# Row sums on TensorE for a quarter of the chunks, and batch-major scaling, in a matmul normalised by row sums

### What does this kernel compute?

```
r_inputs: (1024, 12500) float32, uniform in 0..1;  embeddings: (12500, 64) float32

out = jnp.matmul(inputs, embeddings)               # (1024, 64)
s = jnp.sum(inputs, axis=-1, keepdims=True)        # (1024, 1)
return jnp.where(s > 0, out / s, jnp.zeros_like(out))
```

### Which lines change?

The 98 chunks are now loaded as 22 tiles of four, three of two and four of one; the last tile has 96 rows in place of 128, so 32 rows of padding go. In each tile of four, TensorE sums the last chunk itself, by four matmuls with 32 columns of ones, each over 256 batch columns and into 32 partitions of its own of `sum_ps`; VectorE adds the other three chunks, in one instruction a tile up to tile 16, and one chunk at a time from tile 17. After the last chunk the products come before the sums. ScalarE copies `acc` to SBUF, and TensorE transposes it in 128x128 blocks so that the batch lies on partitions; the sums are turned once, on 256 columns in place of 512, and the reciprocal and the predicate are 128x8, broadcast over 64 features. The predicate moves from GpSimd to VectorE. The host reorders the output accordingly.

```diff
-BODY = 21
-SINGLES = 14
+BODY = 22
+WIDE = 17
+SIZES = [CHUNK_TILE] * BODY + [2] * 3 + [1] * 4
+LAST_ROWS = 96
 SLOTS = 9
...
-        body_sum = sb("body_sum", [P, C, BATCH])
+        wide_sum = sb("wide_sum", [P, ADDED, BATCH])
         tail_sum = sb("tail_sum", [P, BATCH])
-        ones = sb("ones", [P, DIM])
-        sums = sb("sums", [P, HALF])
-        turned = sb("turned", [P, HALF])
+        ones = sb("ones", [P, QUAD])
+        ident = sb("ident", [P, P])
+        turned = sb("turned", [P, BLOCKS * QUAD])
         inverse = sb("inverse", [P, BLOCKS])
-        factor = sb("factor", [P, HALF])
-        positive = sb("positive", [P, HALF], u32)
-        scaled = sb("scaled", [P, HALF])
-        result = sb("result", [P, HALF])
-
-        acc = ctx.enter_context(nc.psum_tensor("acc", [P, HALF], fp32))
-        sum_ps = ctx.enter_context(nc.psum_tensor("sum_ps", [P, HALF], fp32))
+        positive = sb("positive", [P, BLOCKS], u32)
+        acc_sb = sb("acc_sb", [P, HALF])
+        scaled = sb("scaled", [P, BLOCKS, DIM])
+        result = sb("result", [P, BLOCKS, DIM])
+
+        acc = ps("acc", [P, HALF])
+        sum_ps = ps("sum_ps", [P, 512])[:, 0:BLOCKS * QUAD]
+        flip = [ps(f"flip{f}", [P, 512])[:, 0:HALF // 2] for f in range(2)]
 
...
+        def rows_of(n):
+            return LAST_ROWS if n == LAST else P
+
+
+
+        def summed_by_pe(n):
+            if n < BODY:
+                return C - 1
+            return 1 if n in (BODY + 1, BODY + 2) else None
+
+        def added(n):
+            return [c for c in range(SIZES[n]) if c != summed_by_pe(n)] if n != LAST else []
+
+
...
             for n in range(TILES):
                 if n >= SLOTS:
-                    wait_slot_free(sp, n)
-                if n < BODY:
-                    rows = packed[n * C * P:(n + 1) * C * P, :]
-                    sp.dma_start(slot(n)[:], rows.rearrange("(p c) w -> p c w", c=C)
-                                 ).then_inc(landed[n % SLOTS], 16)
-                else:
-                    at = BODY_ROWS + (n - BODY) * P
-                    sp.dma_start(slot(n)[:, 0, :], packed[at:at + P, :]).then_inc(landed[n % SLOTS], 16)
+                    sp.wait_ge(multiplied, n - SLOTS + 1)
+                    wait_added(sp, n - SLOTS)
+                at, k, size = P * sum(SIZES[:n]), rows_of(n), SIZES[n]
+                sp.dma_start(slot(n)[0:k, 0:size, :],
+                             packed[at:at + k * size, :].rearrange("(p c) w -> p c w", c=size)
+                             ).then_inc(landed[n % SLOTS], 16)
...
         @block.tensor
         def _(pe):
-            def multiply(n, c, first, last):
+            def multiply(n, c):
+                k = rows_of(n)
                 for h in range(2):
-                    mm = nc.tensor.matmul(acc[DIM * h:DIM * (h + 1), :], slot(n)[:, c, BATCH:WIDTH],
-                                          slot(n)[:, c, HALF * h:HALF * (h + 1)], start=first, stop=last)
+                    mm = nc.tensor.matmul(acc[DIM * h:DIM * (h + 1), :], slot(n)[0:k, c, BATCH:WIDTH],
+                                          slot(n)[0:k, c, HALF * h:HALF * (h + 1)],
+                                          start=n == 0 and c == 0, stop=n == LAST)
                 return mm
 
-            def sum_rows(x, first, last):
-                for h in range(2):
-                    mm = nc.tensor.matmul(sum_ps[DIM * h:DIM * (h + 1), :], ones[:],
-                                          x[:, HALF * h:HALF * (h + 1)], start=first, stop=last)
+            def sum_rows(x, first=False, last=False):
+                k = x.shape[0]
+                by_group = x.rearrange("p (h u g i) -> p g u h i", h=2, g=GROUPS, i=QUAD)
+                for g in range(GROUPS):
+                    mm = nc.tensor.matmul(sum_ps[QUAD * g:QUAD * (g + 1), :], ones[0:k], by_group[:, g],
+                                          start=first, stop=last)
                 return mm
 
+            pe.wait_ge(ones_ready, 1)
             for n in range(LAST):
                 wait_landed(pe, n)
-                for c in range(chunks(n)):
-                    mm = multiply(n, c, n == 0 and c == 0, False)
+                for c in range(SIZES[n]):
+                    mm = multiply(n, c)
+                c = summed_by_pe(n)
+                if c is not None:
+                    mm = sum_rows(slot(n)[:, c, 0:BATCH], first=n == 0)
                 mm.then_inc(multiplied, 1)
                 if n == FLUSH_AFTER:
-                    pe.wait_ge(ones_ready, 1)
-                    pe.wait_ge(body_added, body_count(BODY - 1))
-                    for c in range(C):
-                        sum_rows(body_sum[:, c, :], c == 0, False)
+                    pe.wait_ge(wide_added, wide_count(WIDE - 1))
+                    for c in range(ADDED):
+                        sum_rows(wide_sum[:, c, :])
             pe.wait_ge(tail_added, tail_count(LAST - 1))
-            sum_rows(tail_sum[:], False, False)
+            sum_rows(tail_sum[:])
             wait_landed(pe, LAST)
-            sum_rows(slot(LAST)[:, 0, 0:BATCH], False, True).then_inc(sums_ready, 1)
-            multiply(LAST, 0, False, True).then_inc(product_ready, 1)
+            multiply(LAST, 0).then_inc(product_ready, 1)
+            sum_rows(slot(LAST)[0:LAST_ROWS, 0, 0:BATCH], last=True).then_inc(sums_ready, 1)
+            pe.wait_ge(ident_ready, 1)
+            for f in range(2):
+                pe.wait_ge(acc_copied, f + 1)
+                for u in range(2):
+                    at = P * (2 * f + u)
+                    mm = nc.tensor.transpose(flip[f][:, P * u:P * (u + 1)], acc_sb[:, at:at + P], ident[:])
+                mm.then_inc(flipped, 1)
 
         @block.vector
         def _(dve):
-            for n in range(1, BODY):
+            for n in range(1, WIDE):
                 if n == 1:
                     wait_landed(dve, 0)
+                else:
+                    dve.wait_ge(wide_added, wide_count(n - 1))
                 wait_landed(dve, n)
-                for h in range(2):
-                    g = slice(2 * h, 2 * h + 2)
-                    if n > 1:
-                        dve.wait_ge(body_added, body_count(n - 1) - 1 + h)
-                    before = slot(0)[:, g, 0:BATCH] if n == 1 else body_sum[:, g, :]
-                    nc.vector.tensor_tensor(body_sum[:, g, :], before, slot(n)[:, g, 0:BATCH],
-                                            ALU.add).then_inc(body_added, 1)
-            for n in range(BODY + 1, LAST):
-                if n == BODY + 1:
-                    wait_landed(dve, BODY)
-                else:
-                    dve.wait_ge(tail_added, tail_count(n - 1))
+                before = slot(0)[:, 0:ADDED, 0:BATCH] if n == 1 else wide_sum[:]
+                nc.vector.tensor_tensor(wide_sum[:], before, slot(n)[:, 0:ADDED, 0:BATCH],
+                                        ALU.add).then_inc(wide_added, 1)
+            done = 0
+            for n in range(WIDE, LAST):
                 wait_landed(dve, n)
-                before = slot(BODY)[:, 0, 0:BATCH] if n == BODY + 1 else tail_sum[:]
-                nc.vector.tensor_tensor(tail_sum[:], before, slot(n)[:, 0, 0:BATCH],
-                                        ALU.add).then_inc(tail_added, 1)
+                for c in added(n):
+                    if n == WIDE and c == 0:
+                        continue
+                    if done:
+                        dve.wait_ge(tail_added, done)
+                    before = tail_sum[:] if done else slot(WIDE)[:, 0, 0:BATCH]
+                    nc.vector.tensor_tensor(tail_sum[:], before, slot(n)[:, c, 0:BATCH],
+                                            ALU.add).then_inc(tail_added, 1)
+                    done += 1
+
 
 
             dve.wait_ge(sums_ready, 1)
-            nc.vector.transpose(turned[:], sum_ps[:]).then_inc(sums_turned, 1)
+            nc.vector.transpose(turned[:], sum_ps).then_inc(sums_turned, 1)
             dve.wait_ge(sums_turned, 1)
-            nc.vector.reciprocal(inverse[:], turned[:].rearrange("p (j q) -> p j q", q=QUAD)[:, :, 0]
-                                 ).then_inc(inverse_ready, 1)
-            dve.wait_ge(inverse_ready, 1)
-            nc.vector.transpose(factor[:].rearrange("p (j q) -> p j q", q=QUAD),
-                                inverse[:].unsqueeze(2).broadcast_to((P, BLOCKS, QUAD))
-                                ).then_inc(factor_ready, 1)
-            dve.wait_ge(factor_ready, 1)
-            dve.wait_ge(product_ready, 1)
-            parts = [slice(0, HALF // 2), slice(HALF // 2, HALF)]
-            for b in parts:
-                nc.vector.tensor_tensor(scaled[:, b], acc[:, b], factor[:, b], ALU.mult).then_inc(scaled_ready, 1)
+            sums = turned[:].rearrange("p (j q) -> p j q", q=QUAD)[:, :, 0]
+            nc.vector.reciprocal(inverse[:], sums).then_inc(scale_ready, 1)
+            nc.vector.tensor_scalar(positive[:], sums, 0.0, None, ALU.is_gt).then_inc(scale_ready, 1)
+
```

(51 more changed lines are left out.)

32 lines of the change are left out of this document (19 added, 13 removed).

### What did one profiled run look like?

How to read it: one execution, slowest core, us unless ns; L and a number is a source line. 1 busy time by engine, 2 the same in 40 slices (tenths; PEclk the granted TensorE clock), 3 DMA queues, 4 the chain that set the end, 5 groups by cost and what they waited for, 6 DMA issues and landing times.

```text
span 141.2 us, 1024 instructions
## 1 busy us (share of the span) xinstructions
PE 96.0 (68%) x416; PEld 28.2 (20%) x416; DVE 107.7 (76%) x59; ACT 1.9 (1%) x2; POOL 2.3 (2%) x7
## 2 busy tenths in 40 slices
PE   0029957856856955955955965865875779999750
PEld 0003311311311311311221221221221133332110
DVE  0000789889878988988987987987988979999762
ACT  3000000000000000000000000000000000000010
POOL 2000000000000000000000000000000000000021
PEclk9999999999999999999999999999999999999997
DMA  5999999999999999999999999999999999999102
GB/s 148 409 439 429 439 424 429 439 419 439 419 439 419 429 434 429 429 419 439 419 434 429 434 429 409 444 424 434 424 429 434 391 410 411 404 413 391 48 0 74
DMA packets 5333, 54.91 MB, mean 389 GB/s; under 512 B 593, under 2 KB 849, under 8 KB 2641
## 3 DMA queue, kind: packets, MB, share of 16 engines
q1 hardware_dynamic: 5184, 54.72, 92.1%
q10 hardware_dynamic: 144, 0.13, 0.3%
HBM read 54.59 MB, written 0.26 MB: 388 GB/s over the span
## 4 chain that ended last, share of the span: by engine, by line
issue 96%; POOLq 1%; POOL 0%; DVE 0%; DVEq 0%
POOLq L32 1%; DVE result L186 0%; POOL result L198 0%; DVEq L32 0%; POOL ones L197 0%; DVEq L185 0%; POOLq L215 0%; POOLq L200 0%
## 5 line engine op out<-in xcount | busy, mean ns | idle before, releaser
L118 PE MATMUL acc<-ring 128*64 128x512 f32 x392 | 91.0, 608 | 39.3 <-DMA ring<-in_packed_dram 39.3
L155 DVE TENSOR_TENSOR body_sum<-body_sum,ring 128x2048 f32<-128x2048 f32 x38 | 85.4, 2288 | 13.3 <-DMA ring<-in_packed_dram 13.3
L118 PEld LDWEIGHTS acc<-ring 128*64 128x64 f32 x392 | 26.6, 139 | 102.5 <-DMA ring<-in_packed_dram 59.4
L155 DVE TENSOR_TENSOR body_sum<-ring 128x2048 f32<-128x2048 f32 x2 | 4.5, 2288 | 15.1 <-DMA ring<-in_packed_dram 15.1
L164 DVE TENSOR_TENSOR tail_sum<-tail_sum,ring 128x1024 f32<-128x1024 f32 x11 | 13.5, 1225 | 0.4
L200 POOL TENSOR_SCALAR positive<-sums 128x512 uint32<-128x512 f32 x1 | 1.5, 1491 | 135.3 <-ACT sums L191 135.3
L124 PE MATMUL sum_ps<-body_sum,ones 128*64 128x512 f32 x16 | 3.6, 592 | 0.0
L191 ACT COPY sums<-sum_ps 128x512 f32<-128x512 f32 x1 | 0.6, 585 | 134.0 <-DVE turned L169 134.0
L169 DVE STREAM_TRANSPOSE turned<-sum_ps 128x512 f32<-128x512 f32 x1 | 0.7, 717 | 2.0 <-PE sum_ps L124 2.0
L124 PEld LDWEIGHTS sum_ps<-body_sum,ones 128*64 128x64 f32 x16 | 1.1, 137 | 2.3 <-issue 2.3
L124 PE MATMUL sum_ps<-tail_sum,ones 128*64 128x512 f32 x4 | 1.1, 618 | 0.7 <-DVE tail_sum L164 0.7
(11 more groups left out here) (4 smaller groups left out, 0.4 us busy)
## 6 DMA issues: line engine op xcount, KB each, us to landing
ring<-in_packed_dram SPq DMA_DIRECT2D x21, 2176.0 KB, 42.2
ring<-in_packed_dram SPq DMA_DIRECT2D x14, 544.0 KB, 13.5
out_dram<-result SPq DMA_DIRECT2D x1, 128.0 KB, 1.8
out_dram<-result ACTq DMA_DIRECT2D x1, 128.0 KB, 1.8
```

What stands on the lines that cost most here:

```text
L118: mm = nc.tensor.matmul(acc[DIM * h:DIM * (h + 1), :], slot(n)[:, c, BATCH:WIDTH], slot(n)[:, c, HALF * h:HALF * (h + 1)], start=first, st ...
L155: nc.vector.tensor_tensor(body_sum[:, g, :], before, slot(n)[:, g, 0:BATCH], ALU.add).then_inc(body_added, 1)
```

### What were the times without the change?

| | |
|---|---|
| median of 3 runs | 143.05 us (142.93 to 143.24) |
| profiled execution, its own time | 143.04 us |
| its span in the trace | 141.2 us |
| granted TensorE clock, mean | 0.995 |
| TensorE matmul busy | 96.0 us (68%), 416 instructions |
| TensorE weight loads busy | 28.2 us (20%) |
| VectorE busy | 107.7 us (76%), 59 instructions |
| ScalarE, GpSimd busy | 1.9 us, 2.3 us |
| HBM read | 54.59 MB |
| load queue | 5184 packets, 54.72 MB, 92.1% of 16 engines' span |

### Faster or slower?

Change in run time: -0.84%.

The kernel takes 141.96 us (median of 4 runs, 141.56 to 142.04) against 143.11 us before: ratio 0.9916, 95% interval 0.9904 to 0.9927, so 1.15 us, or 0.8 percent, faster. (The kernel before is at 143.05 us with three executions and at 143.11 us with four; timed again beside the experiments it took 143.08 us.) The forecast was 140.2 us, and its range, which began at 139.2 and ended at 141.3, does not hold the result. The profiled execution took 141.97 us, with a span of 140.2 us (141.2 before).

A forecast was written before the change was run, and what follows sets the result against it. The prediction took the loads to bound the kernel almost to its end, followed by a serial finish. It summed 0.9 us from loads and 1.9 us from the end to 2.8 us off 143.05, so 140.2 us, range 139.2 to 141.3.

The forecast's parts named there:

- 32 padded rows go, 0.14 MB, worth 0.3 us: In the loads: dropping 32 padded rows of the last tile, 0.14 MB, saves 0.3 us.
- the new sums and finish: After the last load: the stretch to the first store shrinks from 6.9 to 5.0 us, 1.9 us off.
- Loads: Over the whole loading: fewer padded rows and larger tiles in place of ten singles, counted as 0.9 us.
- the term for the larger loads: In the loads: one more full tile and three doubles replace ten singles, 5.6 MB, saving about 0.5 us.
- Where the loads end: At the end of loading, before the change: the last tile is in at about 131.8 us.
- the lag that was to be taken away: Last load to VectorE's last add: done 0.3 us after the load, not 1.4 us.
- The finish itself: Last load to first store: transpose starts at 2.8 us, then about 2.2 us to the store; 5.0 us in all.
- Sums in strips: On TensorE: eight instructions of 256 columns take 0.86 us a sum, or half if four strips overlap.
- the way to 200 us: On TensorE: strips don't overlap, 4.8 us a sum, 8.3 us a tile, near 200 us; chance of slower 0.03.
- VectorE's lighter load: On VectorE, called off the path: its wide add shrinks by a quarter.

The follow-up runs named there:

- the run with the new finish alone: Kernel before with its loads kept, VectorE adding all chunks but the last, strips only for final sums, batch-major scaling: 144.07 us median, 142.74 to 144.62.

### Why was the prediction wrong?

The direction was right, and the size was not: 2.8 us were forecast and 1.15 us measured. The main cause is the last tile's 96 rows. The prediction's step "32 padded rows go, 0.14 MB, worth 0.3 us" is the one that failed. With nothing but the full 128 rows put back, the changed kernel takes 140.90 us in place of 141.96: they cost 1.06 us. The kernel before with 96 rows in its last tile takes 143.63 us in place of 143.08, and the changed kernel with 64 rows 141.97 us, no less than with 96. Packets slow down from 172 ns to about 300 ns and, with 64 rows, to 320 ns and more, and those of the tile before, on the DMA engines that are behind, slow down with them. That earlier tile is the one that VectorE's last add waits for: it is in at 132.18 us, and at 130.92 us with full rows. What in the chip slows a short tile is open.

The rest of the sum came out nearly as forecast: without the 0.3 us for the rows it gives 2.5 us, and the kernel with full rows gained 2.2 us (143.08 to 140.90). Of these, 0.66 us are the larger loads, forecast at 0.6 us, and 1.52 us the new sums and finish, forecast at 1.9 us. Less the 1.06 us for the 96 rows, 1.12 us are left of the gain, beside the 1.15 us measured.

Point by point, on the path to the first store:

- Loads, forecast 0.9 us less: 0.3 us for the rows and about 0.5 us for ten single-chunk loads fewer. The two terms make 0.8, and 5.6 MB at 426 in place of 413 GB/s are 0.4 us, so the 0.9 was counted too high. Measured: the last tile was in at 132.7 us before and 132.9 us after. The larger transfers do bring something: with full rows it is 132.2 us, 0.5 us less, as the packets' own times have it (655 ns for four chunks, 332 for two, 172 for one), and 0.66 us of the kernel's time against single-chunk loads. So the term for the larger loads was about right, and the one for the rows had the wrong sign.
- Where the loads end, read as about 131.8 us from a small DMA share after 131 us. The trace's own landing was 132.7 us (issued at 123.2 us, landed 9.5 us later). So VectorE's adds ended 0.5 us after the last load before, and not 1.4 us. Most of the lag that was to be taken away was not there. This is the second error: the stretch from the last load to the first store was 6.0 us before and not 6.9, and it shrank by 1.2 us (1.5 with full rows) and not by 1.9.
- The finish itself, forecast as 5.0 us from the last load to the store: 4.77 us measured in the changed kernel and 4.45 us with full rows. From the transpose to the store it was 2.2 us forecast and 1.90 us measured (135.77 to 137.67). This mechanism was right and a little better than forecast. That the length behind the last load came out near 5.0 us is in part luck, since what VectorE's last add waits for is the tile before the last.
- Sums in strips, forecast as 0.86 us a chunk or half of it: eight instructions from 133.48 to 134.05 us, 0.57 us, where the kernel before needed 0.9 us a chunk (16 instructions in 3.60 us for four). The strips overlap, but not fully, and the way to 200 us was not taken. TensorE has the room for them.
- VectorE's lighter load was called off the path. In the changed kernel it is: there the last adds wait for loads. But there is little to spare: with the loads of before (14 single chunks, full rows) under the new sums and none of the singles summed by TensorE, the kernel took 144.94 us, and with four of them summed by TensorE 141.56 us.

Added up from the trace: 1.27 us gained from the end of the last add to the store, 0.23 us lost before it, 1.04 us in all, beside the 1.15 us of the medians.

### What carries over to other kernels?

Padding that fills a transfer to 128 partitions need not be waste: here a last tile of 96 or of 64 rows landed 0.7 us later than one of 128, and slowed the full tile before it by 1.3 us. Time the full tile before you drop rows. Near the end, ask which tile the last add waits for and take its landing from its semaphore, not from the DMA share of a slice. Before making a finish shorter, see that no engine is behind the loads and that TensorE doesn't idle just before its last work; in the run with the new finish alone a lag of 1.1 us cost another 1.3 us in clock, in seven of ten executions.

### What did the runs show of the hardware?

- A DMA engine's packet of 4,352 bytes takes 172 ns into a full tile (25.3 GB/s), 8,704 bytes take 332 ns (26.2) and 17,408 bytes 655 ns (26.6). While a last tile of 96 rows was loading they took mostly 240 to 330 ns (284 to 494 ns in the kernel before), and with 64 rows mostly 320 to 470 ns.
- The first and the last of the 16 arrivals of a full load lie 1.5 to 2.2 us apart from the first tile to the last, outside the slow stretch. Already at the first tile of the kernel before, 15 come within 0.6 us and one 1.9 us after the first. Instruction fetches of 16,384 bytes, three to five in a kernel (the last at 130.8 us in the changed kernel), are one packet each and take 1.0 to 1.1 us outside the slow stretch. The arrivals that come late grow with them: one of 16 at the first tile, four after three fetches in the run with the new finish alone, five after four fetches in the changed kernel. That the fetches cause the added lag is read from these counts; it was not tried, and what holds up the one at the first tile is open.
- After 2 us with two matmul instructions the granted clock fell to 0.50 in the run with the new finish alone, and the work from the last products to the transpose took 3.05 us in place of 1.72. In the changed kernel, with 1.60 us busy of 2 us in the same stretch, it stayed at 1.00. The Trainium skill, "TensorE: Matmul & The Clock Gate", in "Part 1: The HAM clock gate", says that an idle TensorE is put back to half rate; this trace agrees.
- VectorE's adds of 1.225 us came 1.26 us apart when the load's wait stood last or was absent, and 1.33 us apart when it stood ahead of the wait for VectorE's own semaphore, with the same sizes. The order alone was not tried.
